# Softplus of the steps, the first four tiles and the means of squares take other places in the order of a fused layer

## The diff under test

On ScalarE and VectorE the softplus of the steps stands earlier (ScalarE: after expert 3 in place of after expert 5; VectorE: before `expert_gated(5)` in place of behind `expert_lo(0)`), and on TensorE the products of the steps stand before the blocks of expert 2. VectorE normalises and splits tiles 0 to 3 before it takes the statistics of tiles 4 to 7. TensorE starts the first expert block after four transposed tiles, and takes a block of expert 1 ahead of the router. Two loads are issued by ScalarE instead of SyncE. In the groups, `mean_square` stands ahead of `gate_silu` in the first half, and at the end of step 0 in the second half.

```diff
--- before.py
+++ after.py
@@ -304,12 +304,9 @@
         def _(sp):
             for i in range(NTT):
                 nc.sync.dma_start(acc[:, i, :], hid[i * P:(i + 1) * P, :]).then_inc(s_hid[i], 16)
-                if i == 0:
-                    nc.sync.dma_start(cst[:, :], consts[:, 0:C_A]).then_inc(S["consts"], 16)
                 if i == 3:
                     nc.sync.dma_start(stg[:, 0, :], wstream[0]).then_inc(s_load[0], 16)
                     nc.sync.dma_start(stg[:, 1, :], wstream[1]).then_inc(s_load[1], 16)
-                    nc.sync.dma_start(rw_raw, rw).then_inc(S["frl"], 16)
             nc.sync.dma_start(stg[:, 2, :], wstream[2]).then_inc(s_load[2], 16)
             nc.sync.dma_start(stg[:, 3, :], wstream[3]).then_inc(s_load[3], 16)
             nc.sync.dma_start(wdt_raw, wdt).then_inc(S["pw"], 16)
@@ -569,20 +566,22 @@
                 mm.then_inc(S["rt_T"], 1)
 
             pe.wait_ge(S["consts"], 16)
-            for i in range(5):
+            for i in range(4):
                 turn_tile(i)
             expert_in(0, 0, 0)
+            turn_tile(4)
             turn_tile(5)
             turn_tile(6)
             expert_in(0, 0, 1)
             turn_tile(7)
+            expert_in(0, 1, 0)
             router()
-            experts_in(0, 1)
+            expert_in(0, 1, 1)
             router_turn()
+            steps_in()
             experts_in(0, 2)
-            steps_in()
+            steps_turn()
             experts_in(0, 3)
-            steps_turn()
             experts_in(0, 4)
             experts_in(0, 5)
             route()
@@ -800,36 +799,35 @@
                 for p in FSTEP[e]:
                     split_first(FPOS[p])
 
+            nc.scalar.dma_start(cst[:, :], consts[:, 0:C_A]).then_inc(S["consts"], 16)
+            nc.scalar.dma_start(rw_raw, rw).then_inc(S["frl"], 16)
             for i in range(4):
                 turned(i)
                 split_first(i)
             act.wait_ge(S["frl"], 16)
             nc.scalar.activation(rwh[:, :, :].rearrange("p k e -> p (k e)"), rw_raw, ACT.Copy).then_inc(S["rwh"], 1)
             turned(4)
-            expert_tanh(0)
             turned(5)
             turned(6)
+            expert_tanh(0)
+            turned(7)
             for p in FSTEP[0]:
                 split_first(FPOS[p])
-            turned(7)
             act.wait_ge(S["pw"], 16)
             nc.scalar.activation(wo_hi[:, 7, :], wdt_raw, ACT.Copy).then_inc(S["wdt_hi"], 1)
+            expert_tanh(1)
             for i in range(2):
                 act.wait_ge(S["rt_q"], i + 1)
                 nc.scalar.activation(logit_rows[:, i, :], (ob, pr[2])[i][0:NE, :], ACT.Copy).then_inc(S["rt_c"], 1)
-            expert(1)
-            expert(2)
+            for p in FSTEP[1]:
+                split_first(FPOS[p])
             act.wait_ge(S["rt_d"], 1)
             nc.scalar.activation(le, le, ACT.Exp).then_inc(S["rt_e"], 1)
             for i in range(2):
                 act.wait_ge(S["pdt"], i + 1)
                 nc.scalar.activation(dt_raw[:, i, :], (sc, pr[2])[i][:, :], ACT.Copy).then_inc(S["dt_raw"], 1)
-            for e in range(3, 6):
-                expert(e)
-            act.wait_ge(S["rt_T"], 1)
-            for i in range(2):
-                src = (tb[0:NE, :], pr[2][0:NE, :])[i]
-                nc.scalar.activation(wT_hi[i], src, ACT.Copy).then_inc(S["rt_hi"], 1)
+            expert(2)
+            expert(3)
 
             act.wait_ge(S["z"], 2)
             nc.scalar.activation(tmp1, dtall, ACT.Abs).then_inc(S["sp_a"], 1)
@@ -837,6 +835,12 @@
             nc.scalar.activation(tmp2, tmp1, ACT.Exp, scale=-1.0).then_inc(S["sp_e"], 1)
             act.wait_ge(S["sp_e"], 1)
             nc.scalar.activation(tmp1, tmp2, ACT.Ln, bias=1.0).then_inc(S["sp_l"], 1)
+            expert(4)
+            expert(5)
+            act.wait_ge(S["rt_T"], 1)
+            for i in range(2):
+                src = (tb[0:NE, :], pr[2][0:NE, :])[i]
+                nc.scalar.activation(wT_hi[i], src, ACT.Copy).then_inc(S["rt_hi"], 1)
             expert(6)
             expert_hi(0)
             expert_hi(1)
@@ -1179,20 +1183,27 @@
                 dve.wait_ge(S["rt_x"], 44)
                 nc.vector.tensor_tensor(wr, wr, wr1, ALU.add).then_inc(S["rt_s"], 1)
 
-            for i in range(9):
-                if i < NTT:
-                    tile_stats(i)
-                if i >= 1:
-                    tile_normalize(i - 1)
-                if 3 <= i <= 7:
-                    tile_lo(i - 3)
+            tile_stats(0)
+            for i in range(1, 4):
+                tile_stats(i)
+                tile_normalize(i - 1)
+            tile_lo(0)
+            tile_normalize(3)
+            for i in range(1, 4):
+                tile_lo(i)
+            tile_stats(4)
+            for i in range(5, NTT):
+                tile_stats(i)
+                tile_normalize(i - 1)
+            tile_normalize(7)
+            tile_lo(4)
             dve.wait_ge(S["rwh"], 1)
             nc.vector.tensor_tensor(rwl[:, :, :].rearrange("p k e -> p (k e)"), rw_raw,
                                     f32(rwh[:, :, :].rearrange("p k e -> p (k e)")), ALU.subtract).then_inc(S["rwl"], 1)
             tile_lo(5)
             tile_lo(6)
+            tile_lo(7)
             expert_gated(0)
-            tile_lo(7)
             dve.wait_ge(S["wdt_hi"], 1)
             nc.vector.tensor_tensor(wo_lo[:, 7, :], wdt_raw, f32(wo_hi[:, 7, :]), ALU.subtract).then_inc(S["wdt_lo"], 1)
             dve.wait_ge(S["tail"], 16 * 4)
@@ -1204,13 +1215,22 @@
             router_exponents()
             expert_gated(2)
             router_weights()
-            expert_gated(3)
-            expert_gated(4)
             for i in range(2):
                 dve.wait_ge(S["dt_T"], i + 1)
                 nc.vector.tensor_tensor(dtall[:, 512 * i:512 * i + 512].rearrange("p (t h) -> p t h", t=4),
                                         (ob[:, :], sc[:, :])[i].rearrange("p (t h) -> p t h", t=4),
                                         dtb_t.unsqueeze(1).to_broadcast([P, 4, NH]), ALU.add).then_inc(S["z"], 1)
+            expert_gated(3)
+            expert_gated(4)
+            dve.wait_ge(S["sp_l"], 1)
+            dve.wait_ge(S["z"], 2)
+            nc.vector.scalar_tensor_tensor(out=tmp2, in0=dtall, scalar=0.0, in1=tmp1, op0=ALU.max, op1=ALU.add
+                                           ).then_inc(S["dtv"], 1)
+            dve.wait_ge(S["dtv"], 1)
+            nc.vector.tensor_scalar(tmp1, tmp2, 0.001, 100.0, ALU.max, ALU.min).then_inc(S["dtv"], 1)
+            dve.wait_ge(S["dtv"], 2)
+            nc.vector.tensor_tensor(dA, tmp1.rearrange("p (t h) -> p t h", t=NTT),
+                                    a_t.unsqueeze(1).to_broadcast([P, NTT, NH]), ALU.mult).then_inc(S["dtv"], 1)
             expert_gated(5)
             dve.wait_ge(S["rt_hi"], 2)
             for i in range(2):
@@ -1220,15 +1240,6 @@
             expert_gated(6)
             expert_weighted(1)
             expert_lo(0)
-            dve.wait_ge(S["sp_l"], 1)
-            dve.wait_ge(S["z"], 2)
-            nc.vector.scalar_tensor_tensor(out=tmp2, in0=dtall, scalar=0.0, in1=tmp1, op0=ALU.max, op1=ALU.add
-                                           ).then_inc(S["dtv"], 1)
-            dve.wait_ge(S["dtv"], 1)
-            nc.vector.tensor_scalar(tmp1, tmp2, 0.001, 100.0, ALU.max, ALU.min).then_inc(S["dtv"], 1)
-            dve.wait_ge(S["dtv"], 2)
-            nc.vector.tensor_tensor(dA, tmp1.rearrange("p (t h) -> p t h", t=NTT),
-                                    a_t.unsqueeze(1).to_broadcast([P, NTT, NH]), ALU.mult).then_inc(S["dtv"], 1)
             expert_weighted(2)
             expert_lo(1)
             expert_gated(7)
@@ -1383,10 +1394,10 @@
                     channel_parameters(g)
                 if half == 1 and s == 4 and not isinstance(g, int):
                     conv_parameters(g + 1)
+                if with_out and s == 1 and half == 0:
+                    mean_square(*before)
                 if has_pair(g, half, s):
                     gate_silu(g, half, s)
-                if with_out and s == 1:
-                    mean_square(*before)
                 if has_pair(g, half, s + 1):
                     block_weights(*pair(g, half, s + 1))
                 if mine:
@@ -1405,6 +1416,8 @@
                     y_lo(*before, NJ - 1)
                 if mine:
                     x_silu(*of_half(g, half, mine[0]), mine[0])
+                if with_out and s == 0 and half == 1:
+                    mean_square(*before)
                 if not (isinstance(g, int) and g < 0):
                     split_out_lo(g, half, s)
                 if with_out and 2 <= s <= 5:
```

## The computation

```python
xn = _layernorm(x)                       # x: 4 x 256 x 512
# mixer: 8 groups of 16 heads of 64, state 128, chunks of 128
proj = xn @ in_proj_w.T                  # gate, xBC, dt
xBC = silu(causal_conv4(xBC) + conv_b)
dt = clip(softplus(dt + dt_bias), 0.001, 100.0)
y = ssd(x, B, C, D, dt)                  # chunked scan, A = -(1..128)
yg = y * silu(gate)
out = yg * rsqrt(mean(yg**2 over the group) + 1e-5) * norm_w
s = out @ out_proj_w.T
# 16 experts of width 56, top 2 of the softmax of xn @ gate_w.T
h = silu(xn @ g.T) * (xn @ u.T)
g = silu(einsum('bei,hei,be->bh', h, d_r, w))
x = x + s * g
```

## The kernel as it stood

| what | value |
|---|---|
| median of three runs | 1646.82 us (1644.72 to 1647.86) |
| the profiled execution, its span | 1648.8 us, 1646.6 us |
| busy: TensorE, VectorE, ScalarE, GpSimd | 97%, 85%, 73%, 58% |
| first expert block starts | 17.86 us |
| the router's first matmul starts | 29.92 us |
| softplus on ScalarE (Abs, Exp, Ln) | 73.72 to 78.2 us, with one table load of 1.28 us ahead of Ln and one of 1.28 us ahead of the Tanh behind it |
| softplus on VectorE, three operations | 2.31, 1.64 and 2.17 us from 83.74 us |
| `gate_silu`, `split_out_lo`, `mean_square` near 297 us | 0.67, 1.78 and 0.15 us |
| stage of the groups starts | about 201 us |

### Its profile

The page is one execution under the profiler, slowest core; times in us unless marked ns, Lnnn a source line. Parts: engine busy times, 40 slices in busy tenths (PEclk is TensorE's granted clock), DMA queues, the critical chain, the costliest instruction groups (busy, mean ns, idle before and its releaser), DMA issues.

```text
span 1646.6 us, 28479 instructions
## 1 busy us (share of the span) xinstructions
PE 1602.2 (97%) x8484; PEld 1270.1 (77%) x8484; DVE 1404.4 (85%) x1664; ACT 1199.2 (73%) x2305; POOL 955.1 (58%) x593
## 2 busy tenths in 40 slices
PE   6989989999999999999999999999999999999998
PEld 4767867877778777787777877877778777787776
DVE  5453699988998899898898899889898899889987
ACT  3522688778787778878777878777787877878782
POOL 3532256666566556666566656666566655666563
PEclk9999999999999999999999999999999999999999
DMA  4332344434444344433443334433443335334442
GB/s 141 96 103 93 109 148 148 147 105 149 130 143 135 122 150 147 138 110 123 150 149 126 126 131 149 135 130 130 139 152 116 137 119 167 126 120 147 150 132 90
DMA packets 83719, 216.48 MB, mean 131 GB/s; under 512 B 10576, under 2 KB 12880, under 8 KB 83424
## 3 DMA queue, kind: packets, MB, share of 16 engines
q1 hardware_dynamic: 83552, 214.45, 39.0%
HBM read 209.43 MB, written 4.98 MB: 130 GB/s over the span
## 4 chain that ended last, share of the span: by engine, by line
PE 74%; DVE 16%; issue 6%; ACT 3%; DVEq 0%; DMA 0%; ACTq 0%; SPq 0%
PE pj L452 13%; PE pj L454 12%; PE pj L453 12%; PE pr L452 8%; PE pr L453 7%; PE pr L454 7%; PE sc L662 6%; DVE conv L1298 5%; PE tb L651 3%; PE sc L666 3%; DVE xc L1312 2%; DVE wo_lo L1362 2%; DVE decay L1326 2%; DVE yT_lo L1354 1%; ACT decay L911 1%
## 5 line engine op out<-in xcount | busy, mean ns | idle before, releaser
L1010 POOL TENSOR_TENSOR w_lo<-stg,w_hi 128x512 fp32r<-128x512 f32 x316 | 495.9, 1570 | 353.6 <-ACT w_hi L885 264.0
L452 PE MATMUL pj<-xT_hi,w_hi 128*128 128x512 f32 x1208 | 478.5, 396 | 11.7 <-DVE conv L1298 5.3
L454 PE MATMUL pj<-xT_hi,w_lo 128*128 128x512 f32 x1208 | 471.8, 391 | 0.0
L453 PE MATMUL pj<-xT_lo,w_hi 128*128 128x512 f32 x1208 | 471.4, 390 | 0.0
L1298 DVE SCALAR_TENSOR_TENSOR conv<-pj,par,conv 128x510 f32<-128x510 f32 (+2 forms) x480 | 357.8, 745 | 85.3 <-ACT conv L893 72.1
L911 ACT ACTIVATE decay<-decay,dtg 128x256 f32<-128x256 f32 (+1 forms) x1024 | 379.0, 442 | 0.0
L1044 POOL TENSOR_TENSOR xc<-xc,thg 128x512 f32<-128x512 f32 x128 | 203.1, 1587 | 197.9 <-DVE xc L1349 197.9
L1050 POOL TENSOR_TENSOR sqsum<-sqsum,sq 128x512 f32<-128x512 f32 x112 | 224.6, 2005 | 114.6 <-ACT sq L937 111.2
L452 PEld LDWEIGHTS pj<-xT_hi,w_hi 128*128 128x128 f32 x1208 | 227.3, 188 | 68.6 <-issue 16.1
L454 PEld LDWEIGHTS pj<-xT_hi,w_lo 128*128 128x128 f32 x1208 | 227.3, 188 | 48.4
L453 PEld LDWEIGHTS pj<-xT_lo,w_hi 128*128 128x128 f32 x1208 | 227.5, 188 | 45.2
(11 more groups left out here) (178 smaller groups left out, 2024.6 us busy)
## 6 DMA issues: line engine op xcount, KB each, us to landing
stg<-wstream SPq DMA_DIRECT2D x387, 256.0 KB, 2.8
decay<-cs_scr SPq DMA_DIRECT2D x128, 768.0 KB, 4.4
acc<-hid SPq DMA_DIRECT2D x8, 256.0 KB, 5.3
out<-acc SPq DMA_DIRECT2D x8, 256.0 KB, 2.0
dt_scr<-decay SPq DMA_DIRECT2D x1, 1024.0 KB, 4.9
gate_scr<-part SPq DMA_DIRECT2D x4, 256.0 KB, 2.0
dtg<-dt_scr SPq DMA_DIRECT2D x16, 64.0 KB, 4.1
stg<-hid SPq DMA_DIRECT2D x4, 256.0 KB, 5.1
```

The lines of the kernel that those rows point to most:

```text
L452: nc.tensor.matmul(dst, hi_w, hi_x, start=first, stop=False)
L453: nc.tensor.matmul(dst, hi_w, lo_x, start=False, stop=False)
L454: return nc.tensor.matmul(dst, lo_w, hi_x, start=False, stop=last)
L1010: nc.gpsimd.tensor_tensor(w_dest(n, 1), stg[:, s % RING, :], f32(w_dest(n, 0)), ALU.subtract).then_inc(S["wl"], 1)
```

## Expected

The prediction took TensorE, busy for 97% of the span, as the bound and looked for its idle time. From 1646.8 us it took 4 (softplus), 4 (start) and 5 (groups), giving about 1634 us, range 1628 to 1641 us.

## On the chip

New time over old: 0.9951, so close to no change.

The changed kernel takes 1638.74 us (median of five runs, 1638.45 to 1641.18), beside 1646.79 us of the kernel before (five runs, 1644.72 to 1647.86). The ratio is 0.9951, with a 95% interval of 0.9940 to 0.9963: about 8 us less. The profiled execution has a span of 1636.3 us and took 1638.45 us; that of the kernel before took 1648.8 us, 2 us over its median, so the traces lie 10.3 us apart and the medians 8 us.

What follows compares the result with a forecast made beforehand.

Steps and rivals of the forecast that it cites:

- The groups: Groups: the x transposes' six waits for the mean square, 7.1 us in all, mostly go with its earlier place; -5 us.
- The feared delay of VectorE: Second halves: VectorE waits at step 0's end for TensorE's step 1 sums; at 1 us, with experts 5, 6 starved, near 1652 us.
- The start: Start: first expert block about 0.4 us earlier, an expert block fills the router's 2.2 us wait, no clock drop; -4 us.
- The softplus: Experts' stage: earlier softplus removes TensorE's 4.5 us wait before a weighting product, less 0.5 us for ScalarE; net -4 us.
- the likeliest case: Whole kernel: the predicted time of 1634 us, with chances of 0.93 for faster, 0.05 for within 0.2%, 0.02 for slower.

## Review

### Why the prediction was right in the whole and wrong in one part

**The main cause is the read of the mean of squares.** TensorE's transposes of x overwrite the bank that VectorE reads for the means. VectorE lags behind in the second half of a group and did this 0.15 us read only after a weight split of 1.7 us and the gate's product of 0.67 us; TensorE waited for it six times, 1.2 us on average. With this move alone the kernel took 1636.61 us beside 1648.18 us, the waits vanished, and the stretch from the first square sums (at about 290 us) to the last became 8.8 us shorter. In the changed kernel it is 8.4 us shorter, and the gain sits in the six places of the waits. With the read of the second half ahead of the gate's product but still behind the split, the changed kernel took 4.9 us more (1643.63 us for 1638.74 us) and 3.3 us of the waits came back, so the split is about half of the distance or a little more. It was not the earlier start that shortened this stretch: with the start alone changed the six waits stayed (6.4 us) and it took 1338.5 us, for 1337.7 us before.

**The groups, foreseen at -5 us.** The term took TensorE's six waits, 7.1 us, less 2 us that might come back further on. The mechanism was right, the size too small: the groups gave 8.4 us in the changed kernel. Hardly any wait came back: the six stretches are all 89.9 us long afterwards. The 7.1 us were themselves a low figure, as the six places gave 1.2 to 1.6 us each; the same six waits add up to 9.7 us in the rows of TensorE's weight loads, so the two figures bracket what was gained. The feared delay of VectorE is there in the trace (it now waits ten times, 12.0 us in all, for TensorE's square sums) but costs nothing that shows: TensorE's other waits for VectorE in that stretch add up to 1.3 us, for 1.2 us before.

**The start, foreseen at -4 us.** With the start alone changed the kernel took 1643.97 us beside 1647.45 us, 3.5 us less (ratio 0.9982, 0.9971 to 0.9993). That GpSimd would bind the first expert block was right, but the block came 1.6 us earlier and not 0.4 us: the inverse deviation of tile 4 on GpSimd came 1.8 us later than before and not 3 us. The prediction gave the two loads that went from SyncE to ScalarE no price. With them gone from SyncE's queue VectorE starts on the second tile of x at 5.21 us for 6.46 us, and 1.2 us is just what both figures were off by. In the profiled executions this start lies at 5.9 to 6.5 us with the loads on SyncE (three kernels) and at 4.9 to 5.2 us with the loads on ScalarE (five kernels); no run moves the loads alone. The expert block put ahead of the router did fill its 2.2 us wait. The clock had fallen to 0.50 in the router and no longer did; but with the old start it stayed at 1.00 in one of three profiled executions, so that part of the gain is not had in every execution.

**The softplus, foreseen at -4 us: this step failed, in sign.** The argument was that VectorE's three operations would run while TensorE had blocks queued, and that ScalarE's part would cost 0.5 us. With the softplus put back in its old place the changed kernel took 1636.46 us, 2.3 us less, and with the softplus alone moved the kernel before took 1652.03 us, 3.9 us more (ratio 1.0025, 1.0014 to 1.0035). What was overlooked is a wait of ScalarE: its program now reaches the softplus before VectorE has added the bias, which stands behind the router's weights. ScalarE stood idle for 4.5 us and then worked 5.8 us on the softplus with its two table loads. The weight splits and the copies of the router's weights behind it came late, and TensorE waited 4.8 us before the first weighting, in place of 4.5 us before the fourth. Behind the wait TensorE ran at half clock again, now over an expert block (about 5.2 us for 2.7 us) where before it had been over the cumulated sums, and two more waits of about 1 us stood ahead. With only the bias addition moved ahead of the router's weights the changed kernel took 1633.02 us, 5.7 us less, ScalarE had no wait there, the first weighting came 4.6 us earlier, and the wait fell to 2.1 us. That shows the idle time of ScalarE as the main cause of the loss; what makes up the other 2.1 us is not shown.

In the sum the groups gave 3 us more than foreseen and the softplus 6 to 8 us less. The time, 1638.74 us, came into the range (1628 to 1641 us) but not to the 1634 us of the likeliest case, and it owes its place in the range in part to luck: a gain that was too small on paper covered half of a loss that was forecast as a gain.

What stays open: the parts measured alone (-11.6, -3.5 and +3.9 us) add up to -11.2 us, and the change has -8.1 us. Part of the difference is TensorE's clock, which fell to 0.50 in some executions and not in others under the same order. The mean granted clock of each execution shows it: the kernel before took 1649.2 us on average in nine executions at 0.995 and 1645.3 us in six at 0.997. All four executions with the means alone moved were at 0.997, so at a like clock that move brought 8.6 us and not 11.6 us, close to the 8.8 us of the traces. Against those 1645.3 us the executions at 0.997 give -1.3 us for the start alone (three), +5.1 us for the softplus alone (four) and -6.1 us for the whole change (three): with the -8.6 us the parts add up to -4.8 us, 1.3 us from the whole, where the medians are 3.1 us apart. With so few executions at one clock the split between start and softplus is good to a microsecond or two at best.

### What to carry to other kernels

A short read that frees a bank belongs in the program as soon as its data are there, ahead of every long operation that nobody waits for: look at who waits for the smallest operations, not at the largest. A chain over two engines may be moved earlier only if each link that it waits for moves as well; an engine with a fixed order passes such a wait on to all its later work. A change of several moves has to be taken apart before it is judged: here they were worth about -9, -1 to -4 and +2 to +5 us, and with one more operation taken along the whole came out 3.4 us below the same kernel without the softplus move (1633.02 us for 1636.46 us). Two loads that change their queue are a move too, and want a price of their own.

### What the runs showed of the hardware

**A small operation of VectorE lasted as long as the GpSimd operation that it met.** The 16 operations of 128x16 that build the router's weights took 3.29 us in the kernel before, at 53.95 us, where GpSimd was idle from 53.3 to 58.3 us, and 6.49 us in the changed kernel, where GpSimd did three subtractions of 1.3 us in the same stretch. Thirteen of the sixteen took 0.3 us each as before; the three that met a subtraction took 1.38, 1.36 and 1.34 us. The first of the three and its subtraction:

```profile
54.09 1.38 DVE L1181 TENSOR_SCALAR gm<-gm 128x16 f32<-128x16 f32 x1
```

```profile
54.12 1.31 POOL L1014 TENSOR_TENSOR w_lo<-stg,w_hi 128x512 fp32r<-128x512 f32 x1 [1.52 <-ACT w_hi L777]
```

The same pair of totals was seen in the other kernels: 3.28 us without GpSimd when the softplus was put back, 6.50 us beside three such subtractions when it was moved alone. The extra 3.2 us are part of why the bias addition came so late. The Trainium skill, in "SBUF — State Buffer", section "SBUF: two separate sides", has VectorE, in an operation of a two-port mode or with two inputs in SBUF, and GpSimd share one pair of ports under an exclusive lock held for a whole instruction; the traces agree, as the slow operations last to within 0.1 us as long as the subtraction beside them.

**The clock after a wait depends on more than the program.** After the same wait of 2.2 us the router's products ran at a granted clock of 0.50 in the kernel before and at 1.00 in the one with the means alone moved, which has the same order there; 0.50 is the lower of the two levels, 1.2 GHz. Behind the waits of 4.5 and 4.8 us ahead of a weighting the lower level came in the kernel before and in the changed one. A wait of 0.78 us before a weighting of the second half of the tokens stands in all eight traces; in three of them the clock fell to 0.50 within about 2 us of its end (with the softplus put back, for instance, the wait ends at 151.71 us and the window 153.3 to 156.3 us has 0.50), and in five it stayed at 1.00. The Trainium skill, in "TensorE: Matmul & The Clock Gate", section "What's actually happening", says that the clock follows how busy the engine has been of late, and that the number of slow matmuls of one kernel varies from run to run. The traces agree as far as they go: the drops stand behind waits of TensorE, and the same wait was followed by a drop in one execution and by none in another.

**A table load cost its own length.** From the end of Exp (63.49 us) to the start of Ln (64.80 us) lie 1.3 us, the 1.28 us of the load and nothing more.
